# Attention probabilities times values: split fp16 products exchanged for fp32 products

## The edit

The probabilities are kept as fp32 alone: one exponential per unit, no subtraction, and the fp32 tile holds all 16 heads. V is one fp32 tile, written by ScalarE alone. TensorE makes one fp32 product per head where it made three fp16 products, and waits for the exponential itself. Each unit has a semaphore of its own that frees its part of the tile. Everything else stays, the filler products too.

```diff
-        V = sb("V", [P, 2, 2, 2, H, DK + 1], fp16)
-        PT = sb("PT", [P, 3 * 1024])
+        V = sb("V", [P, 2, 2, H, DK + 1])
+        PT = sb("PT", [P, 2048])
...
-        P32 = PT[:, 0:1024].rearrange("p (a n) -> p a n", a=2)
-        PH, PL = [PT[:, r * 1024:(r + 1) * 1024].bitcast(fp16).rearrange("p (h n) -> p h n", n=S) for r in (1, 2)]
+        P32 = PT[:, 0:2048].rearrange("p (h n) -> p h n", n=S)
...
-                if u in (0, 3):
-                    wait(act, ("pv_used", "po_ps")[u // 3], b)
-                wait(act, pl_ready[(u + 2) % 4], b + u // 2)
+                wait(act, "po_ps" if u == 3 else pv_used[u], b)
                 act.wait_ge(s["st_ps"], 4 * b + u + 1)
-                act.activation(P32[:, u % 2, :], psST[u % 2][:, :], ACT.Exp)
-                act.activation(PH[:, 4 * u:4 * u + 4, :], psST[u % 2][:, :].rearrange("p (h n) -> p h n", h=4), ACT.Exp)\
+                act.activation(P32[:, 4 * u:4 * u + 4, :], psST[u % 2][:, :].rearrange("p (h n) -> p h n", h=4), ACT.Exp)\
                     .then_inc(s["exp_done"], 1)
...
-            def v_lo(g, p):
-                dve.wait_ge(s["vh_ready"], g + 1)
-                dve.tensor_tensor(V[:, 1, p, :, :, 0:DK], pA[:, :].rearrange("p (b h d) -> p b h d", b=2, d=DK),
-                                  V[:, 0, p, :, :, 0:DK], ALU.subtract).then_inc(s["vl_ready"], 1)
...
-            def exp_lo(b, u):
-                dve.wait_ge(s["exp_done"], 4 * b + u + 1)
-                dve.tensor_tensor(PL[:, 4 * u:4 * u + 4, :].rearrange("p h n -> p (h n)"), P32[:, u % 2, :],
-                                  PH[:, 4 * u:4 * u + 4, :].rearrange("p h n -> p (h n)"), ALU.subtract)\
-                    .then_inc(pl_ready[u], 1)
...
-                pe.wait_ge(pl_ready[u], b + 1)
+                pe.wait_ge(s["exp_done"], 4 * b + u + 1)
                 for k in range(4 * u, 4 * u + 4):
                     h = head_of(k)
-                    for w, r in ((PH, 0), (PH, 1), (PL, 0)):
-                        ins = pe.matmul(pO[:, h, :], w[:, k, :], V[:, r, p, bb, h, :],
-                                        start=(w is PH and r == 0), stop=(w is PL))
-                if u >= 2:
-                    ins.then_inc(s[("pv_used", "po_ps")[u - 2]], 1)
+                    ins = pe.matmul(pO[:, h, :], P32[:, k, :], V[:, p, bb, h, :], start=True, stop=True)
+                ins.then_inc(s["po_ps"] if u == 3 else pv_used[u], 1)
```

More of the change, by code:

```diff
@@ L174, in moe_block_kernel @@
             ln1_stats rstd1 xb_ready xn_ready xT_ps cT_ps xh_ready ch_ready xl_ready cl_ready q_ps k_ps
-            qh_ready kh_ready ql_ready kl_ready v_ps vh_ready vl_ready q_stored k_stored
-            s_ps m_red mm_ready mT_ps mT_ready st_ps exp_done pv_used po_ps on_ready oT_ps oh_ready ol_ready
+            qh_ready kh_ready ql_ready kl_ready v_ps v_ready q_stored k_stored
+            s_ps m_red mm_ready mT_ps mT_ready st_ps exp_done po_ps on_ready oT_ps oh_ready ol_ready
             y_ps x1_ready ln2_stats rstd2 xn2_ready x2T_ps x2T_ready r_ps sc_ready
@@ L186, in moe_block_kernel @@
         xn2_stored = [sem(f"xn2_stored{i}") for i in range(2)]
-        pl_ready = [sem(f"pl_ready{i}") for i in range(4)]
+        pv_used = [sem(f"pv_used{i}") for i in range(3)]
         w_loaded = [sem(f"w_loaded{i}") for i in range(2)]
@@ L448, in x_plus_bo @@
                     .then_inc(s["xb_ready"], 1)
-            def exp_lo(b, u):
-                pool.wait_ge(s["exp_done"], 4 * b + u + 1)
-                pool.tensor_tensor(PL[:, 4 * u:4 * u + 4, :].rearrange("p h n -> p (h n)"), P32[:, u % 2, :],
-                                   PH[:, 4 * u:4 * u + 4, :].rearrange("p h n -> p (h n)"), ALU.subtract)\
-                    .then_inc(pl_ready[u], 1)
             def rstd_2(b):
@@ L468, in step @@
                     if bb == 0:
-                        if batch_in(t, bb, 0):
-                            exp_lo(b, 0)
                         if has(t, 0, G):
@@ L566, in qk_hi, with v_out @@
                 copy(qkc[:, n, :, :], ps[:, :].rearrange("p (k n) -> p k n", k=KT)).then_inc(s[name + "h_ready"], 1)
-            def v_hi(g, p):
+            def v_out(g, p):
                 act.wait_ge(s["v_ps"], g + 1)
                 wait(act, "po_ps", 2 * (g - 1))
-                copy(V[:, 0, p, :, :, 0:DK], pA[:, :].rearrange("p (b h d) -> p b h d", b=2, d=DK))\
-                    .then_inc(s["vh_ready"], 1)
+                copy(V[:, p, :, :, 0:DK], pA[:, :].rearrange("p (b h d) -> p b h d", b=2, d=DK))\
+                    .then_inc(s["v_ready"], 1)
             def exps(b, u):
-                if u in (0, 3):
-                    wait(act, ("pv_used", "po_ps")[u // 3], b)
-                wait(act, pl_ready[(u + 2) % 4], b + u // 2)
+                wait(act, "po_ps" if u == 3 else pv_used[u], b)
                 act.wait_ge(s["st_ps"], 4 * b + u + 1)
-                act.activation(P32[:, u % 2, :], psST[u % 2][:, :], ACT.Exp)
-                act.activation(PH[:, 4 * u:4 * u + 4, :], psST[u % 2][:, :].rearrange("p (h n) -> p h n", h=4), ACT.Exp)\
+                act.activation(P32[:, 4 * u:4 * u + 4, :], psST[u % 2][:, :].rearrange("p (h n) -> p h n", h=4), ACT.Exp)\
                     .then_inc(s["exp_done"], 1)
@@ L632, in step @@
                         if new:
-                            v_hi(t, p)
+                            v_out(t, p)
                         if att:
@@ L690, in _ @@
             dve.memset(xn2[:, 0, :], 0.0).then_inc(s["zeroed"], 1)
-            dve.memset(V[:, 0, :, :, :, DK], 1.0)
-            dve.memset(V[:, 1, :, :, :, DK], 0.0)
+            dve.memset(V[:, :, :, :, DK], 1.0)
             def ln_1_stats(g):
@@ L820, in step @@
                     if bb == 0:
-                        if batch_in(t, bb, 1):
-                            exp_lo(b - 1, 3)
                         if ahead:
@@ L832, in step @@
                             maxima(b + 1, 1)
-                        if att:
-                            exp_lo(b, 1)
                         if batch_in(t, bb, 1):
@@ L838, in step @@
                             ln_2(b - 2, bb)
-                        if att:
-                            exp_lo(b, 2)
                         if new:
@@ L859, in step @@
                             ln_2(b - 2, bb)
-                        if att:
-                            exp_lo(b, 1)
                         if batch_in(t, bb, 1):
                             oT_lo(b - 1)
-                        if new:
-                            v_lo(t, p)
                         if ahead:
                             maxima(b + 1, 0)
-                        if att:
-                            exp_lo(b, 2)
                         if has(t, 0, G - 1):
@@ L1028, in turn_x @@
                 pe.wait_ge(s["xn_ready"], g + 1)
-                wait(pe, "vl_ready", g)
+                wait(pe, "v_ready", g)
                 if known(g) and g == 0:
@@ L1189, in step @@
                             scores(b, 0, q, 1, True)
-                            pe.wait_ge(s["vl_ready"], t)
+                            pe.wait_ge(s["v_ready"], t)
                             values(b, 0, q, 0)
```

## The program it belongs to

```python
def _L0_xcond_ref(query, key, value, tau, delta, Wq, bq, Wk, bk, Wv, bv, Wo, bo):
    B, S, D, H = (2, 512, 256, 16)
    DK = D // H
    q = _split_heads(query @ Wq.T + bq)
    k = _split_heads(key @ Wk.T + bk)
    v = _split_heads(value @ Wv.T + bv)
    scores = jnp.einsum('bhqd,bhkd->bhqk', q, k)
    scores = scores * tau[:, :, None, None] + delta[:, None, None, :]
    scores = scores / jnp.sqrt(jnp.asarray(DK, scores.dtype))
    p_attn = jax.nn.softmax(scores, axis=-1)
    x = jnp.einsum('bhqk,bhkd->bhqd', p_attn, v)
    x = x.transpose(0, 2, 1, 3).reshape(query.shape[0], -1, H * DK)
    return x @ Wo.T + bo
...
x = x + _L0_xcond_ref(_layernorm(x), ctx_1024, ctx_1024, condB_tau[:, None], fside_BxS2_0, ...)
x = x + _L0_ffn_ref(_layernorm(x), ...)   # top 2 of 8 experts
```

## The kernel as it stood

| | |
|---|---|
| time, median of 3 | 600.74 us (599.71 to 603.74) |
| the profiled execution | 601.89 us, span 600.2 us |
| TensorE busy | 452.6 us, 75% of the span |
| TensorE weight loads busy | 365.9 us, 61% |
| VectorE busy | 350.5 us, 58% |
| ScalarE busy | 243.3 us, 41% |
| GpSimd busy | 255.5 us, 43% |
| granted TensorE clock, mean | 0.872 |

### One profiled run, no edit

The page is one execution under the profiler, slowest core; times in us unless marked ns, Lnnn a source line. Parts: engine busy times, 40 slices in busy tenths (PEclk is TensorE's granted clock), DMA queues, the critical chain, the costliest instruction groups (busy, mean ns, idle before and its releaser), DMA issues.

```text
span 600.2 us, 14025 instructions
## 1 busy us (share of the span) xinstructions
PE 452.6 (75%) x4639; PEld 365.9 (61%) x4640; DVE 350.5 (58%) x665; ACT 243.3 (41%) x510; POOL 255.5 (43%) x268
## 2 busy tenths in 40 slices
PE   2435677767767676777214999999999999999970
PEld 2323545545555454545113888888888888889860
DVE  6227667878796969694681656455455455464430
ACT  2314636364646454563001444353353353353420
POOL 6213435454545454541005143554554554544332
PEclk9757867797979898986555999999999999999995
DMA  4455546373727372720202023222322322323122
GB/s 130 136 152 135 156 128 183 106 208 99 208 96 203 99 209 90 193 68 20 96 0 67 23 37 46 44 52 44 46 51 44 52 45 42 52 50 49 19 27 26
DMA packets 44492, 53.01 MB, mean 88 GB/s; under 512 B 4488, under 2 KB 40808, under 8 KB 44328
## 3 DMA queue, kind: packets, MB, share of 16 engines
q1 hardware_dynamic: 35624, 40.46, 23.4%
q0 software_dynamic: 8832, 12.06, 12.3%
HBM read 35.72 MB, written 16.79 MB: 87 GB/s over the span
## 4 chain that ended last, share of the span: by engine, by line
PE 58%; DVE 23%; DMA 6%; issue 5%; ACT 4%; SPq 1%; POOL 1%; DVEq 0%; ACTq 0%; POOLq 0%
PE bank L1010 26%; PE bank L1300 19%; DVE mx L762 4%; DVE mm L770 3%; DVE PT L777 2%; ACT PT L581 2%; PE bank L1278 2%; DVE rs L706 2%; DMA q_dram<-qkc 2%; PE bank L1092 2%; PE bank L1034 1%; DMA QK<-q_dram 1%; PE bank L1097 1%; DMA out_dram<-xn,wr 1%; PE bank L1160 1%
## 5 line engine op out<-in xcount | busy, mean ns | idle before, releaser
L1010 PE MATMUL bank<-xT,w1h 128*128 128x256 f16 x736 | 124.2, 276 | 0.0
L1300 PE MATMUL bank<-w2h,QK 128*128 x736 | 124.1, 273 | 0.0
L1010 PE MATMUL bank<-xT,w1l 128*128 128x256 f16 x368 | 101.4, 276 | 0.0
L1300 PE MATMUL bank<-w2l,QK 128*128 x368 | 100.3, 273 | 0.0
L668 ACT ACTIVATE PT<-bank,bcols 128x256 f32<-128x256 f32 x184 | 73.7, 474 | 14.6 <-PE bank L1010 14.2
L1010 PEld LDWEIGHTS bank<-xT,w1h 128*128 x736 | 72.8, 99 | 9.0
L1300 PEld LDWEIGHTS bank<-w2h,QK 128*128 128x128 f16 x736 | 71.9, 98 | 8.4
L991 DVE TENSOR_TENSOR QK<-PT,QK 128x512 f16<-128x512 f32 x92 | 63.7, 693 | 7.6
L521 POOL DMA_INDIRECT out_dram<-x,wr x24 | 38.9, 1622 | 41.8 <-DMA out_dram<-x,wr 33.9
L777 DVE TENSOR_TENSOR PT<-PT 128x512 f16<-128x512 f32 x48 | 38.2, 795 | 31.0 <-ACT PT L581 31.0
L762 DVE TENSOR_REDUCE mx<-bank 128x4 f32<-128x512 f32 x64 | 43.4, 681 | 16.9 <-PE bank L1093 16.9
(11 more groups left out here) (179 smaller groups left out, 830.8 us busy)
## 6 DMA issues: line engine op xcount, KB each, us to landing
stage<-in_L_ffn_W_dram SPq DMA_DIRECT2D x32, 512.0 KB, 5.3
k_dram<-qkc SPq DMA_DIRECT2D x24, 128.0 KB
QK<-k_dram SPq DMA_DIRECT2D x16, 192.0 KB
q_dram<-qkc SPq DMA_DIRECT2D x24, 128.0 KB
QK<-q_dram SPq DMA_DIRECT2D x16, 192.0 KB
xn_dram<-xn SPq DMA_DIRECT2D x17, 128.0 KB, 4.5
xin<-in_x_dram SPq DMA_DIRECT2D x8, 256.0 KB, 4.2
cin<-in_ctx_dram SPq DMA_DIRECT2D x8, 256.0 KB, 5.7
```

What stands on the lines that cost most here:

```text
L1010: ins = pe.matmul(ps, lhs(a, k), rhs(b_, k), start=first and k == 0 and i == 0, stop=last and k == KT - 1 and i == 2)
L1300: ins = pe.matmul(ps, (hh, hl)[a][p][:, c, i * P:(i + 1) * P], (w2h, w2l)[b_][:, bass.ds(e2 * (FC * D) + c * D, D)], start=(c == 0 and a = ...
```

## Timing with the edit

New time over old: 1.0338, so slower.

| | before | after |
|---|---|---|
| time, median | 601.7 us (599.71 to 603.74, 4 runs) | 620.61 us (619.38 to 628.5, 4 runs) |
| ratio | | 1.0338, 95% interval 1.0288 to 1.0388 |
| span of the profiled execution | 600.2 us | 619.2 us |
| TensorE busy | 452.6 us | 509.2 us (82%) |
| VectorE busy | 350.5 us | 313.8 us (51%) |

What follows compares the result with a forecast made beforehand. VectorE was taken to set the attention stage's pace; less work there, against dearer TensorE loads, was put at 13.8 instead of 15 us per batch. Over some 15 batches that is 18 us: 601 - 18 = 583 us, range 565 to 603.

Steps and rivals of the forecast that it cites:

- The price of an fp32 record: TensorE, attention stage: 93 ns per fp32 record against 35 ns per fp16 load, 1.3 us more per batch.
- the sum: Attention stage: TensorE's 11 us per batch become 12.3 to 12.7, the period 13.8 instead of 15 us, 18 us saved.
- The correction for a lower clock: TensorE, attention stage: at a lower clock the fp32 products add 1.7 instead of 1.3 us per batch.
- VectorE sets the pace: Attention stage: VectorE, busy 32.6 of 40 us, limits the batch; its order gets up to 4.5 us per batch shorter.
- the gain of the removed work: Attention stage, per batch: VectorE's subtraction 2.1 us work and 2.1 waiting, V's subtraction 0.3, ScalarE's exponential 2.4.
- The named way to slower: Attention stage: at 203 ns per fp32 record TensorE needs 15.8 us per batch and becomes limit; 614 us; chance 0.12.
- routing and experts would stay as they were: After the attention stage, from 280 us on: routing and experts stay unchanged.

## Afterwards

### Why the prediction was wrong

The prediction was 583 us (565 to 603); the kernel took 620.61 us. **The main cause of the slowdown is the weight load of the fp32 products on TensorE.** With three fp16 products per head in their place (probabilities and V written as fp16, the low halves left out) and everything else as in the changed kernel, the time was 588.9 us, 32 us less (ratio 0.978 against 1.034). With the fp32 product alone put into the kernel before it was 629.5 us.

**The price of an fp32 record failed, and with it the sum.** The prediction took 93 ns per fp32 record against 35 ns per fp16 one, 1.3 to 1.7 us more per batch. A record is one entry of the trace; an fp32 product has two and an fp16 product one. Measured is a unit of four heads, eight fp32 records: 0.82 us at the full clock and up to 1.73 us at half, against 0.31 and 0.34 us with twelve fp16 records. That is 103 and 216 ns per record. By the timeline about 21 of the 64 units ran at half clock, so TensorE got at least some 43 x 0.5 + 21 x 1.4 = 51 us more of work, 3.2 us per batch, twice the forecast. Part of it filled former pauses; TensorE's busy time between 60 and 280 us rose from 159.6 to 197.5 of 220 us. The 93 ns were the mean of a router group of four records at the full clock, whose first passes quickly: four records take 0.37 us and eight take 0.82 us, so each further one costs 0.11 us. At half clock it is 0.71 and 1.56 us, 0.21 us for each further one. The correction for a lower clock (0.4 us per batch) was far too small.

**That the load of the weights sets the price, and not arithmetic on the moved columns, follows from two comparisons.** First, the router moves 8 columns past its fp32 weights and the value products move 17, and both pay the same 0.11 us at the full clock and 0.21 us at half for a further record. Second, two of the three fp16 products were made to load 127 instead of 128 columns. The ratio to the kernel before rose from 0.978 to 0.998, 12 us. Twelve records went from 0.45 to 0.72 us at the full clock and from 0.49 to 1.14 us at half; within them the full loads stayed at 25 to 28 ns from start to start, and the short ones took 59 and 107 ns. An fp32 record (112 and 213 ns, start to start) is about twice as dear as a short fp16 load; why twice was not tested. The Trainium skill, "TensorE: Matmul & The Clock Gate", section "Weight-path perf modes — Fast Weight Load (FWL) and DoubleRow", says that the fast load is used for 128 weights of a type other than fp32; both halves of that agree with these records. The same page's section "LDWEIGHTS (loading the stationary operand)" gives the load's time in ns as the number of columns over 1.2, so an estimate of 107 ns for 128 columns and 106 ns for 127. The trace is near it for fp32 at the full clock (112 ns) and for the short fp16 load at half (107 ns), and far from it for fp32 at half (213 ns), the short fp16 load at full (59 ns) and the full fp16 load (25 ns); there the measurement decides.

**The clock was left out as something that the change itself moves.** The fp32 units make a half-clock stretch costly, and such stretches got longer: where the kernel before had about 7 us at 0.50 per pair of batches, the changed one had 17 to 20 us in some pairs and 3 to 7 us in others. A pair with a long stretch took 34 us (142.53 to 176.55 us), one without 29.8 us (176.55 to 206.38 us), against 30.7 us per pair before. So it is in the pairs with the long stretch that the changed kernel loses: in the pair without one, the fp32 loads fitted into what the removed work had freed. With nine more fillers per pair the clock of the stage rose from 0.79 to 0.91 and the median time fell to 614.6 us, still 2.2% above the kernel before, though the mean clock of whole executions was then about the same in both (0.87 to 0.89 against 0.86 to 0.88). Without any filler it was 648.4 us. So the clock makes the loss larger, by at least 6 us, and raising it did not remove the loss. Why the low level lasts 3 us in one pair and 17 us or more in others was not settled.

**"VectorE sets the pace" was half right.** The prediction expected some 18 us from the removed subtractions and exponentials after paying for the fp32 loads. Removed with TensorE's load kept at fp16, they gave 13 us without any such payment, and pairs of batches only went from 30.7 to about 30 us. So the gain of the removed work was put too high as well: even with fp32 loads at no extra cost the time would have been near 589 us, above the 583 us forecast, though inside its range. VectorE's 28.1 us of waiting for exponentials did vanish, but waits for the projection's copy (23.3 us) and for the value products (21.0 us, before 14.1) came in their place, and TensorE still waited 27.9 us for the maxima. By the profile's chain of waits that run was held up elsewhere: the way of queries and keys to memory and back, with transfers of expert weights among it, made up 31% of the chain between 60 and 250 us, where in the kernel before it was 5%. That this is what capped the gain is a reading of the chain and was not tested.

**The named way to slower came near by luck in part.** It had TensorE become the limit with 203 ns per fp32 record and gave 614 us at a chance of 0.12. TensorE did become the limit. But by the units' costs above an fp32 record took 140 ns on average ((43 x 0.82 + 21 x 1.73) / 512 us), and 203 ns was the mean length of a load from start to end, which for the fp16 loads read 98 ns where a record takes 26 ns from start to start. That way also counted no change in how long the half clock lasts. The price was too high and the clock was missing, and the two errors partly cancelled. That routing and experts would stay as they were held (317.7 and 316.2 us from the last value product on).

### What to carry to other kernels

Where the weights change with each product and few columns move past them (here 17), TensorE's time is the weight load: price it by type, by number of columns and by both clock levels, since here eight fp32 records took 0.82 or 1.73 us and twelve fp16 records 0.31 or 0.34 us. Take that price from a group of the same number of records, or from the difference between two groups. Fewer instructions on an engine are no saving by themselves. Before work is moved from an engine with pauses to another, look whether that other one's pauses suffice at the lower clock, and count waits ahead of removed work as gained only if nothing else is waited for in their place.

### What the runs showed of the hardware that was not expected

- Loading 127 instead of 128 columns of fp16 weights in two of three products lengthened a group of twelve records from 0.45 to 0.72 us at the full clock and from 0.49 to 1.14 us at half, and the kernel by 12 to 15 us. Per record and from start to start it is 59 against 25 ns at the full clock and 107 against 27 ns at half.
- Full fp16 loads hardly feel the clock (0.31 and 0.34 us per twelve records), while the slow kind doubles with it (0.82 and 1.73 us per eight fp32 records).
- An fp32 record costs the same with 8 and with 17 moving columns, 112 ns from start to start at the full clock and 213 ns at half.
- In the changed kernel TensorE, busy 15.8 of 16 us with fp32 loads, projections and fillers, was granted 0.50 all that time, after a pause of 2.07 us and one of about 1 us; uninterrupted work alone did not bring the clock back soon.
